# Tile steps beside the last router: order of pieces on each engine, two sequences' sums on ScalarE and GpSimd, stores reordered

### What does this kernel compute?

```python
tok = h2.reshape(T, D)                      # T = 16 * 128 tokens, D = 256
probs = jax.nn.softmax(tok @ gate_w.T, axis=-1)
topv, topi = jax.lax.top_k(probs, TOP_K)    # TOP_K = 2 of E = 8
topw = topv / (jnp.sum(topv, axis=-1, keepdims=True) + 1e-09)
combine = jnp.zeros((T, E), tok.dtype).at[jnp.arange(T)[:, None], topi].set(topw)
eg = jnp.einsum('td,eid->eti', tok, wg)
eu = jnp.einsum('td,eid->eti', tok, wu)
eo = jnp.einsum('eti,edi->etd', jax.nn.silu(eg) * eu, wd)
moe_out = jnp.einsum('te,etd->td', combine, eo).reshape(B, S, D)
return hidden + moe_out                     # and the caller adds x once more
```

### What does the change do?

In the tile steps 5 to 7 each engine's piece of the last router moves behind the tile work of the step (or behind more of it). On TensorE the norm transposes come after the gate and up product, and the router product and the ranks at the end of the step. On ScalarE the turned row half comes after the Silu. On VectorE the turned rows, the placing of rows and the weights of the router come after the hidden product, and the first part of the router in step 6 after the tile's low part. At the end sequences 0 and 1 are weighted by ScalarE (two activations each, in steps 36 and 37) and added by GpSimd (steps 36 to 38 and one after the loop); VectorE does the other 14. The stores go out in another order: 2 to 5, 0, 6 to 10, then the last four fetches, then 11, 1, 12 to 15.

```diff
--- before.py
+++ after.py
@@ -317,6 +317,8 @@
         s_rank, s_v = sem("s_rank"), sem("s_v")
         w_lo4p, s_goal = sem("w_lo4p"), sem("s_goal")
         r_in, m_y = sem("r_in"), sem("m_y")
+        m_w, m_p = sem("m_w"), sem("m_p")
+        POOLED = 2
         RV = 11
         GS, L0, L1, L2 = 7, 18, 21, 18
         S_PLACE0 = (0, GS, 2 * GS + L0, 3 * GS + L0 + L1)
@@ -375,6 +377,7 @@
                 if expert and u >= DRAIN[TILES]:
                     expert(u - DRAIN[TILES])
 
+        FETCHED = A_DONE + 6
         W3_STEP = 5
         W31_STEP = 13
         BIASED = GB * NG
@@ -498,7 +501,10 @@
 
             def store_result(b):
 
-                sp.wait_ge(m_y, 2 * b + 2)
+                if b < POOLED:
+                    sp.wait_ge(m_p, 2 * b + 2)
+                else:
+                    sp.wait_ge(m_y, 2 * (b - POOLED) + 2)
                 sp.dma_start(out[b], xres[:, b]).then_inc(d_out, 16)
 
             def load_input(g):
@@ -520,11 +526,18 @@
                     load_input((i - 12) // 3)
             for b in range(BA):
                 load_result(b)
-            for b in range(BA - 3):
+            for b in range(POOLED, 6):
+                store_result(b)
+            store_result(0)
+            for b in range(6, 9):
+                store_result(b)
+            for b in range(9, BA - 1):
                 store_result(b)
             for b in range(BA, B):
                 load_result(b)
-            for b in range(BA - 3, B):
+            store_result(BA - 1)
+            store_result(1)
+            for b in range(BA, B):
                 store_result(b)
             sp.wait_ge(d_out, 16 * B)
 
@@ -740,6 +753,15 @@
                 xg = xres[:, g * GB:(g + 1) * GB]
                 nc.gpsimd.tensor_tensor(xg, xg, x0[:, g * GB:(g + 1) * GB], ALU.add).then_inc(r_in, 1)
 
+            def pooled_add(b, k):
+
+                xb = xres[:, b]
+                pool.wait_ge(m_w, 2 * b + k + 1)
+                pool.wait_ge(r_in, 1)
+                if k == 1:
+                    pool.wait_ge(m_p, 2 * b + 1)
+                nc.gpsimd.tensor_tensor(xb, xb, got_t[:, b, k], ALU.add).then_inc(m_p, 1)
+
             def expert(i):
                 if i >= 3:
                     deliver(i - 3)
@@ -752,6 +774,9 @@
                 expert(i)
                 if i in (20, 23, 26, 29):
                     add_input((i - 20) // 3)
+                if FETCHED - 1 <= i < FETCHED + 2:
+                    pooled_add((i - FETCHED + 1) // 2, (i - FETCHED + 1) % 2)
+            pooled_add(1, 1)
 
 
         @block.scalar
@@ -1034,14 +1059,20 @@
                     act.wait_ge(d_eo[i % NO], 16 * (i // NO))
                 nc.scalar.activation(eo[:, i % NO], bank[4 + i % 2][:, 0:D], ACT.Copy).then_inc(e_o, 1)
 
+            def weigh(b):
+
+                act.wait_ge(s_v, S_WEIGHT)
+                act.wait_ge(got_at[b][0], got_at[b][1] + 16)
+                for k in range(2):
+                    nc.scalar.activation(got_t[:, b, k], got_t[:, b, k], ACT.Copy,
+                                         scale=weight[:, k, b:b + 1]).then_inc(m_w, 1)
+
             def row_half(n, k, src):
 
                 act.wait_ge(n_tp, 2 * n + k + 1)
                 nc.scalar.activation(h_t[:, k], src[:], ACT.Copy).then_inc(n_ev, 1)
 
             def expert(i):
-                if i == 7 - TILES:
-                    row_half(4 * NG - 1, 1, bank[7])
                 if i < NT:
                     x_hi(i)
                 if i == 8 - TILES:
@@ -1049,6 +1080,7 @@
                 if 0 <= i - 1 < NT:
                     gate_silu(i - 1)
                 if i == 7 - TILES:
+                    row_half(4 * NG - 1, 1, bank[7])
                     load_table(ACT.Exp)
                 if 0 <= i - 2 < NT:
                     h_out(i - 2)
@@ -1058,6 +1090,8 @@
             attention2(step)
             for i in range(FIRST, NT + 3):
                 expert(i)
+                if FETCHED - 1 <= i < FETCHED - 1 + POOLED:
+                    weigh(i - FETCHED + 1)
 
 
         @block.vector
@@ -1780,21 +1814,13 @@
                 dve.wait_ge(got_at[b][0], got_at[b][1] + 16)
                 nc.vector.scalar_tensor_tensor(out=xb, in0=got_t[:, b, 0], scalar=weight[:, 0, b:b + 1], in1=xb,
                                                op0=ALU.mult, op1=ALU.add).then_inc(m_y, 1)
-                dve.wait_ge(m_y, 2 * b + 1)
+                dve.wait_ge(m_y, 2 * (b - POOLED) + 1)
                 nc.vector.scalar_tensor_tensor(out=xb, in0=got_t[:, b, 1], scalar=weight[:, 1, b:b + 1], in1=xb,
                                                op0=ALU.mult, op1=ALU.add).then_inc(m_y, 1)
 
             last_norm = 4 * NG - 1
 
             def expert(i):
-                if i == 7 - TILES:
-                    rows_turned(last_norm, NG - 1, 0, bank[6])
-                if i == 8 - TILES:
-                    routing_part(NG - 1, 0, bank[6])
-                if i == 9 - TILES:
-                    place_rows(NG - 1, 0)
-                    place_rows(NG - 1, 1)
-                    routing_part(NG - 1, 4)
                 if i < NT:
                     x_lo(i)
                     goals(i)
@@ -1802,11 +1828,16 @@
                     dve.wait_ge(*sent[2])
                     norm_rows(last_norm, NG - 1)
                 if i == 8 - TILES:
-                    routing_part(NG - 1, 1)
-                    routing_part(NG - 1, 2)
-                    routing_part(NG - 1, 3)
+                    for part in range(4):
+                        routing_part(NG - 1, part, bank[6] if part == 0 else None)
                 if 0 <= i - 1 < NT:
                     hidden(i - 1)
+                if i == 7 - TILES:
+                    rows_turned(last_norm, NG - 1, 0, bank[6])
+                if i == 9 - TILES:
+                    place_rows(NG - 1, 0)
+                    place_rows(NG - 1, 1)
+                    routing_part(NG - 1, 4)
                 if i == 10 - TILES:
                     list2[0]()
                     list2[1]()
@@ -1820,13 +1851,12 @@
                     seq_weights(BA, GB, S_LIST[2] + 3)
 
             attention2(step)
-            FETCHED = A_DONE + 6
             for i in range(FIRST, NT + 3):
                 expert(i)
-                if i >= FETCHED:
-                    result(2 * (i - FETCHED))
-                    result(2 * (i - FETCHED) + 1)
-            for b in range(2 * (NT + 3 - FETCHED), B):
+                if i > FETCHED:
+                    result(POOLED + 2 * (i - FETCHED - 1))
+                    result(POOLED + 2 * (i - FETCHED - 1) + 1)
+            for b in range(POOLED + 2 * (NT + 2 - FETCHED), B):
                 result(b)
 
 
@@ -2287,12 +2317,6 @@
             number = {}
 
             def expert(i):
-                if i == 7 - TILES:
-                    pe.wait_ge(g_ol, NG * 4 * GB)
-                    pe.wait_ge(g_x, B)
-                    pe.wait_ge(n_xn, 4 * NG)
-                    for k in range(KD):
-                        norm_transposes(4 * NG - 1, k, bank[6 + k])
                 if 0 <= i - 1 < NT:
                     number[i - 1] = tile_expert(i - 1)
                 if i < NT:
@@ -2300,13 +2324,19 @@
                 if 0 <= i - 1 < NT:
                     gate_up(i - 1, number[i - 1])
                 if i == 7 - TILES:
-                    router_product(NG - 1, bank[6])
-                if i == 9 - TILES:
-                    ranks(NG - 1, bank[7])
+                    pe.wait_ge(g_ol, NG * 4 * GB)
+                    pe.wait_ge(g_x, B)
+                    pe.wait_ge(n_xn, 4 * NG)
+                    for k in range(KD):
+                        norm_transposes(4 * NG - 1, k, bank[6 + k])
                 if 0 <= i - 2 < NT:
                     hidden_turned(i - 2)
                 if 0 <= i - 3 < NT:
                     expert_down(i - 3, number.pop(i - 3))
+                if i == 7 - TILES:
+                    router_product(NG - 1, bank[6])
+                if i == 9 - TILES:
+                    ranks(NG - 1, bank[7])
 
             attention2(step, expert)
             for i in range(FIRST, NT + 3):

```

### What does the profiler show before the change?

The page is one execution under the profiler, slowest core; times in us unless marked ns, Lnnn a source line. Parts: engine busy times, 40 slices in busy tenths (PEclk is TensorE's granted clock), DMA queues, the critical chain, the costliest instruction groups (busy, mean ns, idle before and its releaser), DMA issues.

```text
span 1186.8 us, 22331 instructions
## 1 busy us (share of the span) xinstructions
PE 1142.5 (96%) x7602; PEld 1018.2 (86%) x7637; DVE 728.9 (61%) x1587; ACT 645.7 (54%) x1840; POOL 505.9 (43%) x566
## 2 busy tenths in 40 slices
PE   9999999999999999999999999999999999986995
PEld 8989999999999999998997788888888888865974
DVE  3666555334443454358777877777777777765556
ACT  4555444444344444554655767666666676753552
POOL 4111131113111312312328766665886687754463
PEclk9999999999999999999999999999999999999998
DMA  9200000000000002023011009900000100133537
GB/s 347 70 1 1 19 2 18 1 1 1 1 19 1 1 1 90 1 107 107 19 34 57 1 29 315 260 1 1 15 19 6 50 23 15 36 82 112 157 98 241
DMA packets 47265, 70.07 MB, mean 59 GB/s; under 512 B 4279, under 2 KB 39355, under 8 KB 46171
## 3 DMA queue, kind: packets, MB, share of 16 engines
q1 hardware_dynamic: 43475, 59.69, 16.1%
q0 software_dynamic: 3408, 8.43, 2.0%
q10 hardware_dynamic: 272, 0.52, 0.1%
HBM read 40.24 MB, written 29.30 MB: 59 GB/s over the span
## 4 chain that ended last, share of the span: by engine, by line
PE 87%; DVE 4%; issue 3%; ACT 2%; POOL 2%; another core or an unknown queue 1%; DMA 1%; POOLq 0%; SPq 0%; DVEq 0%; ACTq 0%
PE bank L1878 15%; PE bank L1915 11%; PE bank L2068 10%; PE bank L1946 7%; PE bank L2122 7%; PE bank L1888 5%; PE bank L2213 5%; PE bank L1906 5%; PE bank L2148 4%; PE bank L2008 3%; PE bank L1896 2%; PE bank L2256 2%; PE bank L2283 2%; PE bank L2178 2%; PE bank L2188 2%
## 5 line engine op out<-in xcount | busy, mean ns | idle before, releaser
L592 POOL TENSOR_TENSOR p<-p,rinv 128x512 f32<-128x512 f32 x64 | 66.5, 1040 | 403.5 <-DVE rinv L1424 403.5
L946 ACT ACTIVATE p<-bank,nb,rq 128x128 f32<-128x128 f32 x256 | 113.8, 454 | 89.3 <-DVE nb L1647 89.3
L813 ACT ACTIVATE p<-bank,nmax 128x128 f32<-128x128 f32 x256 | 90.5, 366 | 115.6 <-DVE nmax L1412 115.4
L667 POOL TENSOR_TENSOR qr<-qr,rb 128x512 f32<-128x512 f32 x64 | 82.5, 1288 | 72.2 <-DVE rb L1601 70.7
L1420 DVE COPY pt<-bank 128x512 f32<-128x512 f32 x64 | 44.2, 691 | 106.1 <-PE bank L1896 105.5
L1878 PE MATMUL bank<-cur_hi,wqk_hi 128*128 128x512 f32 x256 | 107.7, 421 | 0.6 <-DVE cur_lo L1361 0.6
L1878 PE MATMUL bank<-cur_lo,wqk_hi 128*128 128x512 f32 x256 | 101.0, 394 | 0.0
L1878 PE MATMUL bank<-cur_hi,wqk_lo 128*128 128x512 f32 x256 | 100.8, 394 | 0.0
L822 ACT ACTIVATE o_hi<-bank,bqkv 128x512 fp32r<-128x512 f32 x64 | 44.2, 690 | 95.8 <-PE bank L1906 95.5
L1428 DVE SCALAR_TENSOR_TENSOR o_lo<-bank,bqkv,o_hi 128x512 fp32r<-128x512 f32 x64 | 48.0, 750 | 49.6 <-ACT o_hi L822 49.6
L1915 PE MATMUL bank<-wo_hi,o_hi 128*128 128x256 f32 x256 | 77.6, 303 | 0.3 <-DVE o_lo L1428 0.2
(11 more groups left out here) (274 smaller groups left out, 3653.2 us busy)
## 6 DMA issues: line engine op xcount, KB each, us to landing
token_scratch<-empty SPq DMA_DIRECT2D x1, 17415.0 KB, 61.0
xs<-token_scratch SPq DMA_DIRECT2D x39, 129.0 KB
wqk_raw<-in_wqk SPq DMA_DIRECT2D x8, 512.0 KB, 10.2
gate<-gates_scratch SPq DMA_DIRECT2D x8, 512.0 KB
got_t<-expert_scratch SPq DMA_DIRECT2D x16, 256.0 KB, 3.8
w_raw<-in_w SPq DMA_DIRECT2D x2, 1408.0 KB, 5.9
xres<-in_x SPq DMA_DIRECT2D x4, 512.0 KB, 8.5
wv_raw<-in_wv SPq DMA_DIRECT2D x8, 256.0 KB, 10.1
```

The source lines that it names most:

```text
L592: nc.gpsimd.tensor_tensor(p1[:, h % 2], p1[:, h % 2], rinv[:, h % 2].unsqueeze(2).broadcast_to([P, GB, T]), ALU.mult).then_inc(a_pn, 1)
L667: nc.gpsimd.tensor_tensor(qr[:, s.u % 2], qr[:, s.u % 2], rb[:], ALU.add).then_inc(g_qr, 1)
L813: last = nc.scalar.activation(p1[:, h % 2, b], bank[3][:, b * T:(b + 1) * T], ACT.Exp, bias=nmax[:, h % 2, b:b + 1], accum_out=rsum[:, h % ...
L946: last = nc.scalar.activation(p2[:, (s.u - 3) % 2, j], bank[3][:, j * T:(j + 1) * T], ACT.Exp, scale=rq[:, (s.u - 3) % 4, j:j + 1], bias=n ...
```

### How fast was the old version?

| | |
|---|---|
| Time, median of 3 runs | 1189.03 us (1187.38 to 1189.57) |
| The profiled execution's own time | 1188.75 us |
| Span of its trace | 1186.8 us |
| TensorE busy | 1142.5 us, 96% |
| VectorE busy | 728.9 us, 61% |
| ScalarE busy | 645.7 us, 54% |
| GpSimd busy | 505.9 us, 43% |
| Chain that ended last | TensorE 87%, VectorE 4%, issue 3%, ScalarE 2%, GpSimd 2%, others 1% or less |
| TensorE busy in 1060 to 1080 us | 15.69 of 20 us, granted clock 1.00 |
| TensorE busy in 1080 to 1100 us | 10.04 of 20 us, granted clock 0.80 |
| TensorE busy in 1100 to 1120 us | 20.00 of 20 us, granted clock 0.95 |

### What was expected?

Between 1068 and 1098 us a cycle through four engines was taken to bind the kernel, at the end the last delivery's DMA and last fetch. 1189.03 - 0.8 (router) - 0.2 (end) = 1188.0 us, range 1182.5 to 1191.0.

### What happened to the run time?

The edit hardly moved the run time (+0.19%).

The changed kernel took 1191.61 us (median; 1190.07 to 1193.55) against 1189.03 us for the kernel before (1187.38 to 1191.39): ratio 1.0019, 95% interval 1.0013 to 1.0025. By the medians it is 2.6 us slower; a ratio with its interval is estimated over all runs and need not be the quotient of two medians. Its profiled execution took 1191.5 us, with a span of 1189.8 us where before had 1186.8.

The account below looks back on a forecast made before the run.

Parts of the forecast that it names:

- no difference as the likeliest case: Whole kernel: 1188.0 us, no difference that counts from 1189.03; chance 0.42 for the same.
- One store fewer behind the last fetch gives about 0.3 us back: At the end, behind the fetch of the last four sequences: one store fewer there, a gain of about 0.3 us.
- the whole end at -0.2 us: End of the kernel, through the last delivery's DMA and the last fetch: all changes there together gain 0.2 us.
- Frees about 2 us of VectorE that was not on this chain: At the end: two sequences summed elsewhere free about 2 us of VectorE, which was not on the chain.
- Later deliveries: At the end: a GpSimd addition just ahead of the last three deliveries may cost up to 0.5 us.
- The router stage: Between 1068 and 1098 us: two TensorE waits, 2.5 us together, are reached; 0.5 to 1 us gained, 0.8 in the sum.
- sends starting 1.5 us later: Last router: rows placed about 1.5 us later; sends that much later push ScalarE's wait out and eat the gain.
- ScalarE's long wait: Router stage: ScalarE's Silu stood 8.17 us for something outside the five engines; TensorE's third wait there was 6.79 us.
- VectorE's low part of tile 8: Router stage: this operation then waits for the placing of rows, done about 1.5 us later, so little gain stays.
- DMA engines filled by the sends and by the input load beside them: Router stage: eight sends from 1082.74 us filled the DMA engines during ScalarE's 8.17 us wait; the input load stays beside them.
- The case in which ScalarE gets past the wait: Strongest way to faster: ScalarE passes its long wait before the DMA engines fill, returning up to 6.79 us; faster 0.36.
- The slower case: Later sends hold ScalarE 2 us longer and GpSimd additions delay the last deliveries by 0.5 us: 1191.6 us; slower 0.22.

### Why was the prediction wrong?

The forecast was 1188.0 us with a range of 1182.5 to 1191.0 and no difference as the likeliest case. Measured were 1191.61 us, 0.19% slower and outside the range.

**The main cause is the last fetch, held behind stores that wait for VectorE.** The change puts the stores of sequences 2 to 5, 0 and 6 to 10 ahead of the fetches of the last four sequences, in SyncE's program order, and begins VectorE's sums a tile step later. VectorE ends sequence 10 at 1179.46 us, so the fetches start at 1180.05 us instead of 1177.12, and the end follows them unchanged: the last sum ends 7.55 us after them, before 7.50. With the stores of sequences 9 and 10 alone moved behind the fetches, the kernel took 1189.58 us (before, beside it: 1189.27, interval about 1 us either way). That is 2.0 us less than the changed kernel's 1191.61, and from the last delivery to the fetches it took 2.24 us where the changed kernel takes 4.25. With the new end and the old router order it took 1192.75 us, with the new router order and the old end 1189.48, both against 1189.27.

**"One store fewer behind the last fetch gives about 0.3 us back" is the step that failed.** It counted one store less behind the fetches and left out what the stores ahead of them wait for. Before, SyncE issued nine stores, and VectorE had ended sequence 8 at about 1174.8 us, well before the last delivery landed at 1177.00. Ten stores up to sequence 10 need VectorE's work up to there. Before, even that was done at 1176.66 us; the changed kernel has it 2.80 us later, because its sums begin 3.55 us later (1169.10 us, before 1165.55) and some are longer, with only two sequences fewer to sum. With the sums begun one step earlier, VectorE ended sequence 10 at 1177.49 us, and the fetches followed the last delivery's landing at once, with all ten stores still ahead of them. The ten stores, and the first sum moving from step 37 to 38, could be read from the diff. The forecast put the whole end at -0.2 us, and with the end alone changed the kernel was slower (ratio 1.0024, 1.0013 to 1.0035). The term had the wrong sign, about -0.3 us forecast against +1.3 us (delivery to fetch 4.25 us, before 2.97), or +2.0 against the kernel with two stores moved back (2.24).

**"Frees about 2 us of VectorE that was not on this chain" was wrong twice.** The time was not freed, since busy VectorE is 728.8 us against 728.9, and VectorE came onto the chain. Sums of 0.48 us took 0.70 to 0.94 beside GpSimd's additions. The Trainium skill, SBUF — State Buffer, section Who interferes with whom, states that a VectorE instruction with two inputs in SBUF contends with a GpSimd instruction that reads SBUF. The trace agrees: 0.48 us became 0.83, and the one-column `goal` operation that ends as an addition begins took 0.42 us where it took 0.21.

**Later deliveries: the direction was right, the size and the path were not.** The forecast allowed up to 0.5 us for GpSimd's additions in GpSimd's own queue. Counted from the turning of tile 13, behind the router stage, the last delivery is 0.95 us later (69.60 us, before 68.65), and 0.9 to 1.0 us later in four more kernels with the new end. GpSimd's queue was not what held it: GpSimd stood idle for 1.08 us ahead of the last delivery but one. The delay comes through VectorE: between the low part of tile 38 and its hidden product lie 3.46 us where 2.54 lay before (1168.16 to 1171.62, before 1167.38 to 1169.92), which makes 0.92 of the 0.95. How much of the kernel's time it costs is open: the kernel with two stores moved back keeps these late deliveries, and was not measurably slower than before.

**The router stage: the small outcome was right, its parts in part.** The forecast counted a gain of 0.8 us there, from 0.5 to 1 us at TensorE, and said that sends starting 1.5 us later could eat it, if ScalarE's long wait ended when they had drained. With the router pieces alone the ratio is 1.0000 (0.9991 to 1.0009). Tile steps did get ahead by more than forecast, tile 8 by 2.28 us, tile 9 by 1.67 and tile 11 by 6.9 us, while the sends began 0.7 us later and not 1.5. VectorE's low part of tile 8 did wait behind the placing of rows, as forecast, which cost TensorE 0.52 us. ScalarE's waits took the lead back: two of 10.0 us in sum (1.82 and 8.17) became three of 12.0 us in sum, which ended at 1099.27 us instead of 1097.06. But the reason given, DMA engines filled by the sends and by the input load beside them, is not borne out: the DMA engines were busy 0.58 of the 8.17 us before the change and 0.34 of the longest wait after it, and with the input loads moved four tiles later the waits kept 10.8 us and the kernel took 1192.44 us. What the wait is for stays open. The case in which ScalarE gets past the wait and 6.79 us come back was not seen in any kernel.

**The slower case had nearly the right time, 1191.6 us, by a wrong sum, which is luck:** its terms were 2 us of ScalarE's wait and 0.5 us of deliveries (which make 1191.5), where the router stage alone measures no loss and the end alone measures the loss.

### What carries over to other kernels?

SyncE's queue was worked off in program order here, so the store of sequence 10, placed ahead of the fetches, made them wait for all that it waited for: they were issued 4.25 us after the last delivery, and 2.24 us with two stores moved behind them. Before moving one, find when the last producer ends and compare it with when the load could start. Work shifted from VectorE to GpSimd was not free for VectorE (0.48 us became 0.70 to 0.94 beside an addition): price it with the lengthened operations, and look where they stand relative to the last pieces of the pipeline. And a lead won ahead of a long wait, as tile 11's 6.9 us, cannot be counted until it is known what ends the wait.

### What did the runs show of the hardware?

ScalarE's long wait is not tied to a place in its program. It falls ahead of different instructions (high part and Silu in one kernel, eviction, high part and Silu in another), on products that TensorE had long started. What it follows in the eight traces is GpSimd's unbroken run of indirect transfers, sends and overdue deliveries 1.27 us or so apart: with 10 of them from 1082.74 us, the last ending at 1095.15, the wait ended at 1097.06; with 11 from 1083.45, ending at 1097.18, it ended at 1099.27. Counted so, the wait ends 1.9 to 2.2 us behind the run in seven of the eight traces; with the new end and the old router order the long one of 6.82 us ended 1.0 us behind it. This also tells how the router's lead may be lost: the two kernels with the old router order have 10 transfers in the run, the six with the new one have 11. That is a relation and not a shown cause, because the deliveries themselves need ScalarE's output. Two other causes are not seen in the traces: the DMA engines were not full (busy 0.58, 0.34 and 0.34 of the longest wait before, after, and with the input loads moved), and no instruction packet was moved between 1086 and 1100 us before or after. A kernel with real pauses between the transfers was not run.

More stores ahead of the fetches did not lengthen the last delivery: its landing took 2.85 and 2.36 us with nine stores there, 2.12 with eight and 2.24 with ten, in the kernels where it stood on the chain.
